# Reordering the prologue of a two-layer graph network kernel, with the activation table loaded at once

### What does this kernel compute?

```python
# L0, for each of 16 graphs with 512 nodes and 128 features
adj_hat = adj + eye(N)
d = sum(adj_hat, -1) ** -0.5
x = layernorm(x + relu((d[:, None] * adj_hat * d[None, :] @ x) @ W.T + b))
# L1
xc = x.T                                          # per graph
h = relu(bn1(conv1d(xc, conv1_w)))                # kernel size 1
h = bn2(conv1d(h, conv2_w, pad=8))                # 17 taps
x_conv = relu(h + xc).T
s = x @ w_se.T + b_se                             # 3 columns
A = exp(-(sq[:, None] + sq[None, :] - 2 * s @ s.T))   # sq = sum(s * s)
msg = relu(x @ w_msg.T + b_msg)
x_in = concat([x_conv, A @ msg], -1)
gi, gh = x_in @ w_ih.T + b_ih, x @ w_hh.T + b_hh
r, z = sigmoid(gi_r + gh_r), sigmoid(gi_z + gh_z)
out = layernorm(x + (1 - z) * tanh(gi_n + r * gh_n) + z * x)
```

### Which lines change?

Nothing is computed that was not computed before, apart from one small ScalarE copy into an unused tile. On ScalarE that copy comes first, so the activation table is loaded ahead of the first transfer's arrival. On TensorE the adjacency product of graph 0 is done in one piece ahead of graph 1's first product; the messages of graph 0 (which now also wait for `x1h`), then tap sum B1, then the first convolution of graph 0, then part of B3 come ahead of the transposes of graph 1. On VectorE graph 0's first-layer output comes ahead of graph 1's scaling, and the low parts and `far_signals` change places. On GpSimd graph 1's inverse square root comes ahead of tap sum C2.

```diff
--- before.py
+++ after.py
@@ -97,6 +97,7 @@
         whhh, whhl = sb("whhh", [P, 3 * D], FP32R), sb("whhl", [P, 3 * D], FP32R)
         bn_fac = sb("bn_fac", [P, 4])
         bn_tmp = sb("bn_tmp", [P, 4])
+        table_out = sb("table_out", [P, 1])
         gbias2 = sb("gbias2", [P, 2])
         gbias = sb("gbias", [P, 2])
         neg_half = sb("neg_half", [P, NB])
@@ -418,6 +419,8 @@
             def messages(pair, par, s):
 
                 pe.wait_ge(x1T_ok, after(pair, s))
+                if pair == 0 and s == 0:
+                    pe.wait_ge(x1h_ok, 1)
                 for b in range(NB):
                     if s == 1 and b == NB - 1:
                         pe.wait_ge(mb_ok, of_pair(pair, 1, 4))
@@ -612,20 +615,19 @@
             spare_products(9)
             pe.wait_ge(first_in, 16)
             first_layer_in(0)
-            first_layer_adj(0, 0, 2)
+            first_layer_adj(0)
             first_layer_in(1)
-            first_layer_adj(0, 2)
             first_layer_adj(1)
             spare_products(5)
             transpose_x1(0, 0)
+            pe.wait_ge(columns_in, 16)
+            messages(0, 0, 0)
             tap_sum("B1")
+            pe.wait_ge(w_hi, CONV1_WEIGHTS)
+            pe.wait_ge(w_lo, CONV1_WEIGHTS)
+            conv1(0, 0, 0, True)
             tap_sum("B3", 0, 1)
             transpose_x1(0, 1)
-            pe.wait_ge(w_hi, CONV1_WEIGHTS)
-            pe.wait_ge(w_lo, CONV1_WEIGHTS)
-            pe.wait_ge(columns_in, 16)
-            conv1(0, 0, 0, True)
-            messages(0, 0, 0)
             conv1(0, 0, 1, True)
             messages(0, 0, 1)
             tap_sum("B3", 1)
@@ -859,6 +861,8 @@
                     mixed_hi(pair + 1, 0, False)
                     mixed_hi(pair + 1, 1, False)
 
+            act.wait_ge(spare_ok, 1)
+            nc.scalar.activation(table_out[:], gc[:, 0, 0, 0:1], ACT.Copy)
             degree(0, 0, True)
             degree_second()
             x1_norm(0, 0)
@@ -866,14 +870,15 @@
             weights_hi(0, CONV1_WEIGHTS)
             x1_out(0, 0, 0, False)
             act.wait_ge(taps_in, 16)
-            act.wait_ge(sum_mm, 1)
-            weights_hi(CONV1_WEIGHTS, up_to("B1"))
+            weights_hi(CONV1_WEIGHTS, CONV1_WEIGHTS + 1)
             x1_norm(0, 1)
-            x1_out(0, 0, 1, False)
             act.wait_ge(fold_ok, 1)
             act.wait_ge(halo_ok, 2)
             conv1_out(0, 0, True)
+            x1_out(0, 0, 1, False)
             b2_hi(0, 0, True)
+            act.wait_ge(sum_mm, 1)
+            weights_hi(CONV1_WEIGHTS + 1, up_to("B1"))
             act.wait_ge(far_taps, 3)
             weights_hi(up_to("B1"), up_to("B2"))
             conv1_out(0, 1, True)
@@ -1263,31 +1268,31 @@
             dve.wait_ge(first_in, 16)
             nc.vector.tensor_scalar(minus_half_ident[:], ident, -0.5, None, ALU.mult).then_inc(ident_ok, 1)
             scale_in(0, 0)
-            scale_in(0, 1)
             dve.wait_ge(b0_in, 16)
             first_layer_out(0, 0)
             first_layer_sum(0, 0)
+            scale_in(0, 1)
             first_layer_norm(0, 0)
             small_weights()
             first_layer_out(0, 1)
             first_layer_sum(0, 1)
             first_layer_norm(0, 1)
+            x1_lo(0, 0, 0)
             weights_lo(0, CONV1_WEIGHTS)
             small_weights_folded()
             second_half_norm()
-            x1_lo(0, 0, 0)
-            weights_lo(CONV1_WEIGHTS, up_to("B1"))
+            message_out(0, 0, True)
+            weights_lo(CONV1_WEIGHTS, CONV1_WEIGHTS + 1)
+            far_signals(0, 0)
             x1_lo(0, 0, 1)
-            message_out(0, 0, True)
             b2_lo(0, 0)
-            weights_lo(up_to("B1"), up_to("B2"))
+            weights_lo(CONV1_WEIGHTS + 1, up_to("B2"))
             message_out(0, 1, True)
             b2_lo(0, 1)
             dist_rows(0, True)
             near_lo(0, 0)
             weights_lo(up_to("B2"), up_to("B3"))
             near_lo(0, 1)
-            far_signals(0, 0)
             far_signals(0, 1)
             weights_lo(up_to("B3"), up_to("A2"))
             far_lo(0, 0)
@@ -1391,8 +1396,8 @@
             degrees(0, 1)
             first_rsqrt(0, 0)
             rsqrt(bn_tmp[:, 0:2], bn_tmp[:, 0:2], (fold_var, 1), fold_pow)
+            first_rsqrt(0, 1)
             tap_sum_c2()
-            first_rsqrt(0, 1)
             tap_sums_a2_b2()
             near_signals(0, 0, True)
             near_signals(0, 1, True)
```

### What did one profiled run look like?

How to read it: one execution, slowest core, us unless ns; L and a number is a source line. 1 busy time by engine, 2 the same in 40 slices (tenths; PEclk the granted TensorE clock), 3 DMA queues, 4 the chain that set the end, 5 groups by cost and what they waited for, 6 DMA issues and landing times.

```text
span 433.5 us, 7032 instructions
## 1 busy us (share of the span) xinstructions
PE 418.1 (96%) x2333; PEld 323.4 (75%) x2333; DVE 353.3 (82%) x894; ACT 265.6 (61%) x538; POOL 145.3 (34%) x160
## 2 busy tenths in 40 slices
PE   7989989999999999999999999999999999999993
PEld 5858737897488956898478975899578984889673
DVE  2488977899679986899689987899878996799845
ACT  3278744765576845776556755768457746666434
POOL 1260142326142171424432271323523252421313
PEclk9999999999999999999999999999999999999999
DMA  8950544016330446107350255305361173000011
GB/s 298 355 174 2 192 124 147 25 57 235 103 119 25 151 141 192 52 1 240 105 166 24 98 194 135 110 2 192 119 183 41 14 273 87 17 2 2 2 50 48
DMA packets 42789, 48.71 MB, mean 112 GB/s; under 512 B 1664, under 2 KB 25856, under 8 KB 42624
## 3 DMA queue, kind: packets, MB, share of 16 engines
q1 hardware_dynamic: 42752, 48.25, 34.4%
HBM read 44.05 MB, written 4.19 MB: 111 GB/s over the span
## 4 chain that ended last, share of the span: by engine, by line
PE 86%; DVE 4%; DMA 3%; ACT 3%; POOL 1%; SPq 1%; issue 1%; DVEq 0%; ACTq 0%; POOLq 0%
PE ps L348 17%; PE ps L349 16%; PE ps L350 16%; PE ps L485 12%; PE ps L377 10%; PE ps L425 3%; PE ps L383 3%; DMA xT<-in_xT 2%; PE ps L561 2%; PE ps L405 2%; PE ps L478 1%; PE ps L435 1%; PE ps L367 1%; DMA adjT<-in_adjT 1%; DVE em L1036 1%; ACT w2h L669 1%
## 5 line engine op out<-in xcount | busy, mean ns | idle before, releaser
L1313 POOL TENSOR_TENSOR rstd<-rstd,neg_half 128x4 f32<-128x4 f32 x32 | 50.8, 1586 | 135.4 <-DVE rstd L907 133.4
L348 PE MATMUL ps<-sig_h,w2h 128*128 128x256 f32 x320 | 92.9, 290 | 0.8 <-issue 0.8
L349 PE MATMUL ps<-sig_l,w2h 128*128 128x256 f32 x320 | 90.8, 284 | 0.0
L350 PE MATMUL ps<-sig_h,w2l 128*128 128x256 f32 x320 | 90.7, 283 | 0.0
L348 PEld LDWEIGHTS ps<-sig_h,w2h 128*128 128x128 f32 x320 | 60.6, 189 | 4.3 <-issue 2.8
L349 PEld LDWEIGHTS ps<-sig_l,w2h 128*128 128x128 f32 x320 | 60.4, 189 | 0.3
L350 PEld LDWEIGHTS ps<-sig_h,w2l 128*128 128x128 f32 x320 | 60.4, 189 | 0.0
L485 PE MATMUL ps<-em,msg 128*128 128x512 f32 x128 | 57.4, 592 | 0.0
L377 PE MATMUL ps<-adjT,yd 128*128 128x512 f32 x112 | 49.6, 594 | 2.2 <-POOL adjT L1321 2.2
L1360 POOL TENSOR_TENSOR gate_tiles<-gate_tiles,x1T 128x512 f32<-128x512 f32 x16 | 23.8, 1490 | 61.8 <-DVE gate_tiles L1099 56.7
L377 PEld LDWEIGHTS ps<-adjT,yd 128*128 128x128 f32 x112 | 20.7, 189 | 30.0 <-issue 22.5
(11 more groups left out here) (168 smaller groups left out, 966.1 us busy)
## 6 DMA issues: line engine op xcount, KB each, us to landing
adjT<-in_adjT SPq DMA_DIRECT2D x15, 1024.0 KB, 5.5
adjN<-in_adjN SPq DMA_DIRECT2D x14, 1024.0 KB, 5.8
adjT<-in_adjT SPq DMA_DIRECT2D x18, 256.0 KB, 3.7
xN<-in_xN SPq DMA_DIRECT2D x16, 256.0 KB, 2.8
out<-mixed SPq DMA_DIRECT2D x15, 256.0 KB, 2.6
em<-in_w2T SPq DMA_DIRECT2D x1, 1088.0 KB, 10.5
adjN<-in_adjN SPq DMA_DIRECT2D x2, 512.0 KB, 3.9
gate_tiles<-in_staged SPq DMA_DIRECT2D x1, 576.0 KB, 10.1
```

Of the source, the lines that this page charges most:

```text
L348: nc.tensor.matmul(o, wh, parts[0], start=start, stop=False)
L349: nc.tensor.matmul(o, wh, parts[1], start=False, stop=False)
L350: return nc.tensor.matmul(o, wl, parts[0], start=False, stop=stop)
L1313: nc.gpsimd.tensor_tensor(out_, src, neg_half[:, 0:out_.shape[1]], ALU.pow).then_inc(done, 1)
```

### How fast was the old version?

| | |
|---|---|
| median of 3 runs | 435.04 us (434.76 to 436.61) |
| the profiled execution, timed | 435.29 us |
| its span in the profile | 433.5 us |
| TensorE busy | 418.1 us, 96% of the span |
| VectorE, ScalarE, GpSimd busy | 353.3, 265.6, 145.3 us |
| TensorE's part of the chain that ended last | 86% |

### Faster or slower?

New time over old: 1.0131, so slower.

The changed kernel took 441.14 us (median of 4 executions, 439.85 to 442.19) against 434.90 us: a ratio of 1.0131, 95% interval 1.0107 to 1.0154, so 6.2 us slower. The change was forecast to add 0.9 us.

The account below looks back on a forecast made before the run. TensorE was taken to bound the kernel, graph 1's chain the prologue. Later transposes 1.7 us minus 0.6 at the low part gave 1.1, less about 0.2 slack: 435.04 + 0.9 = 435.9 us, range 434.2 to 437.2.

Parts of the forecast that it names:

- graph 1's chain sets the end: Prologue: a chain through graph 1's adjacency product, norm, transposes and first convolution to the adjacency load at 54.14 us sets the end.
- a delay reaches it almost whole: Prologue: a delay of graph 1 should reach the end almost whole, with nothing in the loop changed.
- doing graph 0's part sooner is worth nothing: Prologue: graph 0's part is done sooner but has slack; spare products hold TensorE until 23.2 us, so transposes come no sooner.
- the copies of graph 0's features being done at 25.1 us: TensorE waits for copies x1T and x1h until 25.1 us, 1.1 us in which it formerly made tap sums.
- The 4.4 us of TensorE work: Ahead of graph 1's transposes: messages 0.95 us, four tap products 1.8, first convolution 0.8, two further tap products 0.9.
- The term for TensorE's order: Work now ahead of graph 1's transposes makes them start at 29.5 us, 1.7 later than 27.82.
- the 1.6 us that graph 1's norm should gain: Graph 1's norm gains about 1.6 us, unused by the transposes; if they came sooner it counts, giving 433.5 us.
- The two gains: Graph 1's norm: the 0.97 us operation falls back to some 0.2, and its power no longer stands behind tap sum C2.
- The 0.6 us forecast back at graph 1's low part: VectorE's low part of graph 1, free of GpSimd's tap sums, should give back 0.6 us.

### Why was the prediction wrong?

The main cause of the 6.2 us: the new orders delay the chain of graph 1 in two places and leave TensorE idle at both, and behind each idle time its clock falls to 1.2 GHz in the middle of the chain. VectorE's order starts graph 1's adjacency product 1.75 us late (TensorE idle for 2.16 us), TensorE's order puts 1.5 us more ahead of graph 1's transposes and leaves nothing to do behind them (idle for 2.43 us), and the two falls of the clock cost 3.2 us. With VectorE's scaling of graph 1 put back, the kernel took 438.26 instead of 441.14 us; with the order behind graph 0's transposes put back, 438.91 us; with both, 435.81 us, against 434.94 us before the change. The chain's own stations, in us, from the two traces:

| station | before | after | later by |
|---|---|---|---|
| graph 1's adjacency product starts | 16.60 | 18.35 | 1.75 |
| it ends | 21.05 | 24.68 | 3.63 |
| graph 1's transposes start | 27.82 | 32.95 | 5.13 |
| graph 1's first convolution starts | 30.99 | 35.82 | 4.83 |
| last part of tap sum B3 done, ScalarE copies it | 33.72 | 40.22 | 6.50 |
| adjacency load of the next pair starts | 54.14 | 60.55 | 6.41 |

Point by point:

- That graph 1's chain sets the end, and that a delay reaches it almost whole, was right: 6.41 us at the load of the next pair's adjacency, 6.7 us in the span.
- That doing graph 0's part sooner is worth nothing was right: its first-layer output started 0.9 us sooner (15.78 instead of 16.72 us) and its transposes came no sooner. But the prediction took from it that the head of the prologue costs nothing, and left it out of the sum: it started its sum from the copies of graph 0's features being done at 25.1 us, a time read before the change, and they were done at 28.4. This is the step that failed. The 4.4 us of TensorE work that it added to this start were right: from 28.54 us, where the messages start, to 32.95. On VectorE, graph 1's scaling had been moved behind graph 0's first-layer output, which stands behind a load of the bias that ended its wait at 15.78 us; the output and its sum take another 1.8 us. The scaling began at 17.62 us instead of 14.93. TensorE, which before had the second half of graph 0's adjacency product to fill that time, stood idle for 2.16 us. That is 1.75 us at the start of graph 1's product, a term missing from the sum; with the clock behind it, 3.63 us at the product's end. VectorE's order decides when TensorE's next operand is there, and the prediction followed TensorE's own list only.
- The clock was the other missing term. It was 1.00 in every stretch of the prologue before, and the prediction priced all products at that. After the waits of 2.16 and 2.43 us it was 0.50; the 32 adjacency products took 5.20 us in the chain instead of 3.59, and graph 1's messages with the last tap products 3.39 us instead of 1.76, 3.2 us in all. With spare products put into both waits and all orders left as changed, the clock stayed at 1.00 and the kernel took 438.71 us, 2.4 us less, 3.3 us by the profiled executions. On this the Trainium skill, "Advanced Engine Details and Errata", section Clock Domains, states that the array clock is gated to 1.2 GHz when idle. The traces agree, with 0.50 behind these two waits; behind single waits of up to 1.82 us the clock stayed at 1.00.
- The term for TensorE's order, messages, tap sum, convolution and tap products ahead of graph 1's transposes, was forecast at 1.7 us. The transposes start 5.13 us late when the product ends 3.63 us late, so the order added 1.5 us: this term was about right. Against the run with the order behind graph 0's transposes put back, where the way from the product's end to the transposes took 6.0 us and not 8.3, it costs 2.3 us. VectorE's half of graph 1's normalised features was done at 31.33 us, and TensorE reached them 1.45 us later, at 32.78.
- Of the 1.6 us that graph 1's norm should gain, the rows of before allow half. The two gains that the prediction names, the operation of 0.97 us falling back to 0.2 and the power no longer standing behind tap sum C2, are one: both ended with C2 at 25.3 us, as GpSimd's timeline before the change shows (C2, then the power):

```profile
23.99 1.27 POOL L1349 TENSOR_TENSOR gate_tiles<-em 128x512 f32<-128x512 f32 x1 [1.77 <-DMA em<-in_w2T]
25.36 1.06 POOL L1313 TENSOR_TENSOR rstd<-rstd,neg_half 128x4 f32<-128x4 f32 x1
```

  The operation did fall from 0.97 to 0.17 us, and with the other orders put back and GpSimd's new order kept the way from the product's end to the transposes was 6.0 us instead of 6.8. But C2 now runs behind the norm and beside VectorE's next work: one subtraction took 1.76 us instead of 0.68, and from the product's end to graph 1's convolution it was 10.0 us, 9.9 before. In the changed kernel a small operation beside C2 took 1.11 us instead of 0.16, ahead of graph 1's features. So GpSimd's new order moved a collision instead of removing it.
- The 0.6 us forecast back at graph 1's low part was mostly absent: 0.90 us instead of 1.27, but behind `far_signals`, which had been moved ahead of it, collided with GpSimd and took 1.30 + 0.65 us where the same two pieces took 0.43 + 0.42 before. From the transposes to the convolution the way was only 0.3 us shorter.
- The early table load is worth nothing here: alone in the kernel before it gave 435.74 us against 435.13, ratio 1.0017 (1.0002 to 1.0032). It starts graph 0's inverse square root 1.3 us sooner, at 6.97 us instead of 8.29, but graph 0's scaling on VectorE only 0.15 us sooner, at 9.19 us instead of 9.34, as that then waits for TensorE's feature product.

Late transfers are not the cause. In the profiled execution the first row of graph 1's adjacency was there at 12.16 us instead of 11.03, but all that graph 1's scaling reads was there by 16.2 us and VectorE began it at 17.62. Five other kernels with the same early table load and the same order of transfers had that row at 10.6 to 10.8 us, so its lateness is variation between executions and not the change; in the two of them with the changed VectorE order the product started at 18.35 and 18.80 us, and in the one with only VectorE's scaling put back at 16.09.

Left open: how much of the last 0.9 us, between 435.81 us with both orders put back and 434.94 us before, is GpSimd's order, how much the product in one piece and how much the table load; the interval of that ratio, 0.9999 to 1.0033, allows that there is no difference at all. Issuing the loads of the bias and of graph 0's nodes earlier gave 440.70 us and brought the product no sooner (18.53 us), as graph 1's own transfers then came later, so it is not shown how much of the head's loss the loads make and how much the 1.8 us of VectorE work. An estimate from the trace with the spare products gives most of it to the loads: graph 0's product ended at 13.91 us, the output and its sum take 1.8 us and the scaling 0.7, so without waiting for the two loads graph 1's product could have started near 16.4 us instead of 18.35.

### What carries over to other kernels?

When one engine's list is reordered, follow the critical chain's operand on the other engines' lists as well: an operation moved ahead of it brings along everything that it waits for itself, here a load. In a prologue where the bottleneck engine is fed by many short steps, price a new TensorE wait like these of 2.2 and 2.4 us at more than the delay that it stands for, since the clock behind each fell to half and cost 1.6 us more; dependency-free products in the waits gave back 2.4 us here, although the first wait ended no sooner for them. Filling work ahead of the wait on the critical operand is harmless only while that operand isn't there: once it is, each product ahead of it counts in full.

### What did the runs show of the hardware?

- In the first 46 us the TensorE clock stood at 0.50 only behind waits of 2.16 to 3.99 us, at both places and in each of the four traces that had such a wait. Behind the single waits of 0.76 to 1.82 us in the same prologue it stayed at 1.00.
- VectorE and GpSimd hold each other up. Before the change a tap sum of GpSimd that began beside a VectorE subtraction, at 27.14 us, took 1.86 us, and 1.28 us in the changed kernel, where no such subtraction ran. There a VectorE subtraction of 128x266 values took 1.30 us from 33.02 to 34.32 us, while GpSimd's tap sum ran until 34.03, and 0.43 us where GpSimd was idle; one of 128x512 took 1.76 us instead of 0.68 with the two orders put back. The Trainium skill, "SBUF — State Buffer", section "SBUF: two separate sides", describes the ports that the two share as an exclusive lock for a whole instruction. The traces agree: the delayed subtraction ended 0.29 us after GpSimd's operation did.
- Transfers issued at the same time land up to 1.6 us apart between executions: graph 1's first adjacency row between 10.57 and 12.16 us with the same order of transfers, and the times of the changed kernel's four executions spread over 2.3 us.
